# Layer 0's score products stacked along the contraction, probabilities kept where the stacked queries were

**Profile.** One profiled execution on the slowest core, in us unless ns is written; L12 is line 12 of the kernel. 1 busy time (PEld: TensorE's weight loads), 2 busy tenths in 40 slices (PEclk: granted clock), 3 DMA queues, 4 the chain that ended last, 5 costly groups with the idle time before them and its releaser, 6 DMA issues.

```text
span 763.3 us, 11000 instructions
## 1 busy us (share of the span) xinstructions
PE 678.1 (89%) x4150; PEld 470.8 (62%) x4150; DVE 342.7 (45%) x606; ACT 271.6 (36%) x512; POOL 96.6 (13%) x89
## 2 busy tenths in 40 slices
PE   3998899999999898899999898899999898888795
PEld 2765666766656666575656666575657566565363
DVE  5624551737543424436543424346552434345603
ACT  1223334343145342342244343432244343332061
POOL 5502300230010011050010002050010003000000
PEclk9889899999989999999989999999989999998787
DMA  8743110010000031010000031010000030000002
GB/s 240 188 105 123 50 52 1 20 52 2 1 1 1 0 111 52 21 52 1 1 2 0 1 110 52 20 53 1 1 1 1 1 110 11 1 11 1 0 1 69
DMA packets 22445, 29.04 MB, mean 38 GB/s; under 512 B 10979, under 2 KB 14227, under 8 KB 22400
## 3 DMA queue, kind: packets, MB, share of 16 engines
q1 hardware_dynamic: 20816, 22.57, 10.5%
q0 software_dynamic: 1584, 5.80, 2.3%
HBM read 17.16 MB, written 9.60 MB: 35 GB/s over the span
## 4 chain that ended last, share of the span: by engine, by line
issue 50%; PE 27%; DVE 10%; POOL 8%; ACT 2%; DMA 2%; POOLq 0%; SPq 0%; DVEq 0%; ACTq 0%
PE bank L1045 18%; PE bank L991 2%; POOL XL L539 2%; PE bank L1273 2%; DVE cmax L926 1%; DMA loaded_Wq<-in_Wq 1%; POOL CAS_sb L506 1%; POOL KB0L_sb L506 1%; POOL KB0H_sb L506 1%; DVE nmax L883 1%; POOL XH L542 1%; DVE PO L902 1%; DVE o L846 1%; DVE nmax L817 1%; PE bank L1121 1%
## 5 line engine op out<-in xcount | busy, mean ns | idle before, releaser
L608 ACT ACTIVATE P<-bank 128x512 f32<-128x512 f32 x80 | 45.7, 596 | 114.4 <-PE bank L1126 80.7
L680 ACT ACTIVATE PO<-bank 128x384 f32<-128x384 f32 x128 | 54.5, 497 | 47.8 <-PE bank L1045 47.5
L926 DVE TENSOR_REDUCE cmax<-bank 128x1 f32<-128x512 f32 x96 | 59.6, 680 | 24.5 <-PE bank L1045 24.5
L1273 PE MATMUL bank<-PO,X1N_sb 128*64 128x192 f32 x512 | 58.3, 368 | 0.0
L817 DVE TENSOR_REDUCE nmax<-bank 128x8 f32<-128x512 f32 x64 | 40.4, 685 | 23.6 <-PE bank L1045 23.5
L1273 PEld LDWEIGHTS bank<-PO,X1N_sb 128*64 128x64 f32 x512 | 36.2, 151 | 16.6 <-issue 9.8
L1045 PE MATMUL bank<-nmaxT,ones_sb 128*128 128x512 f32 x112 | 45.4, 405 | 0.0
L1045 PE MATMUL bank<-GS_sb,CAS_sb 96*128 96x512 f32 x96 | 37.7, 465 | 5.2 <-DVE cmax L926 4.2
L863 DVE SCALAR_TENSOR_TENSOR X_sb<-bank,bo_sb,X_sb 128x512 f32<-128x512 f32 x24 | 17.8, 749 | 53.9 <-PE bank L1045 53.9
L1045 PE MATMUL bank<-CAS_sb,GS_sb 97*128 97x384 f32 x128 | 39.1, 408 | 3.0 <-DMA CAS_sb<-cmaxT 2.3
L1045 PE MATMUL bank<-PO,V_sb 128*128 128x512 f32 x80 | 37.2, 606 | 3.8 <-ACT PO L651 2.1
(11 more groups left out here) (171 smaller groups left out, 1341.5 us busy)
## 6 DMA issues: line engine op xcount, KB each, us to landing
X_sb<-in_xT POOLq DMA_DIRECT2D x6, 768.0 KB, 4.9
out_T<-x1T SPq DMA_DIRECT2D x8, 512.0 KB, 2.9
X_sb<-in_xT SPq DMA_DIRECT2D x2, 768.0 KB, 10.5
scratch_V<-early_V SPq DMA_DIRECT2D x1, 1280.0 KB, 6.8
V_sb<-scratch_V SPq DMA_DIRECT2D x4, 320.0 KB, 3.4
GS_sb<-q1H SPq DMA_DIRECT2D x16, 64.0 KB, 2.0
out_T<-x1T SPq DMA_DIRECT2D x8, 128.0 KB, 2.9
KT<-scratch_KT SPq DMA_DIRECT2D x4, 192.0 KB, 2.7
```

The source lines that it names most:

```text
L608: R0.read(nc.scalar.activation(P0[:, i % SLOTS], R0.bank("sT", s, i)[:], ACT.Exp, scale=SCALE0), "sT", s, i)
L680: R1.read(nc.scalar.activation(PCA[:, n % CSLOTS], R1.bank("csT", p, kt)[:, 0:PC], ACT.Exp, scale=SCALE1), "csT", p, kt)
L926: R1.read(nc.vector.tensor_reduce(cmax2[:, m, s:s + 1], R1.bank("cmax", m, s)[:], axis=AX.X, op=ALU.max), "cmax", m, s)
L1273: last = nc.tensor.matmul(sums1[64 * i:64 * i + 64, 0:C], X1N[:, kt, head:head + 64], PCA[:, n % CSLOTS, C * i:C * i + C], start=(kt == 0) ...
```

**Timings so far.**

| what | value |
|---|---|
| median of 3 runs | 764.3 us |
| the profiled execution | 765.18 us, span 763.3 us |
| TensorE matmuls (PE) | 678.1 us, 89% of the span, x4150 |
| VectorE (DVE) | 342.7 us, 45% |
| ScalarE (ACT) | 271.6 us, 36% |
| GpSimd (POOL) | 96.6 us, 13% |
| mean granted TensorE clock | 0.942 of full speed |

**Task.**

```python
q = (hidden_states @ Wq).reshape(B, Sq, HEADS, head_dim).transpose(0, 2, 1, 3)
k = (encoder_hidden_states @ Wk).reshape(B, Skv, HEADS, head_dim).transpose(0, 2, 1, 3)
v = (encoder_hidden_states @ Wv).reshape(B, Skv, HEADS, head_dim).transpose(0, 2, 1, 3)
scores = jnp.einsum('bhqd,bhkd->bhqk', q, k) / jnp.sqrt(jnp.asarray(head_dim, q.dtype))
probs = jax.nn.softmax(scores, axis=-1)
out = jnp.einsum('bhqk,bhkd->bhqd', probs, v)
out = out.transpose(0, 2, 1, 3).reshape(B, Sq, H) @ Wo + bo
x = out + residual                     # layer 0
...
hs = _mha(query, keyt, valt)           # layer 1, 8 heads
ca_hs1 = _mha(ca_q1, residual, residual)
ca_hs2 = _mha(ca_hs1 @ Wq, ca @ Wk_ca, ca @ Wv_ca)
return (hs + ca_hs2) @ Wout + b_out + residual
```

**Modification.**

- The high keys, high keys again and low keys of a pair stand on partitions 0 to 95 of one tile, KS0, with the table for the maxima on partitions 96 to 115. The queries' high, low and high parts and the maxima stand on the same partitions of QS0. One product over 116 rows gives the scores of a pair.
- QS0 is filled by DMAs from the sync engine's queue: 30 per half for the queries (64 KB each) and three that copy the maxima to pairs 1 to 9; ScalarE writes those of pair 0. Nine DMAs per batch gather the keys, which GpSimd then masks with one instruction (three masked low-key instructions are gone).
- The exponential of pair p is written over QS0's pair p, which has been read by then. All ten pairs' probabilities stay until the end of the half, where all value products and sums now are.
- Layer 1's split of its input uses layer 0's XH and XL. The orders START and STEADY are rewritten. The first loads are issued in three parts, the second after the keys of layer 0 are stored, the third after the first half's stacking.

```diff
-ATTEND0 = ([("sT", 0), ("sT", 1), ("sT", 2), ("sT", 3)], [("sT", 4), ("sT", 5), ("pv", 0)],
-           [("sT", 6), ("sT", 7)], [("sT", 8), ("sT", 9), ("pv", 1)], [("pv", 2)])
+ATTEND0 = ([("sT", 0), ("sT", 1), ("sT", 2)], [("sT", 3), ("sT", 4)], [("sT", 5), ("sT", 6)], [("sT", 7), ("sT", 8)],
+           [("sT", 9)], [("pv", 0), ("pv", 1), ("pv", 2)])
+
+
+SEG = [slice(0, 32), slice(32, 64), slice(64, 96)]
+SHIFT = slice(96, 96 + H0)
+SPREAD = [1, 3, 6, PAIRS0]
 
 
...
+START = [("clear",), ("load_first", 0), ("keys", 0), ("store_keys",), ("load_first", 1), ("split_query",),
+         ("split0", 0, 0), ("load0", 0),
+         ("blocks0", 0), ("project0", 0, 0, 0), ("project0", 0, 0, 1), ("project0", 0, 0, 2), ("load_first", 2),
+         ("values0_of", 0),
+         ("tables", 0), ("split_weights", 0, "Wo0"), ("maxima0", 0, 0, 0), ("split0", 0, 1), ("keys", 1),
+         ("maxima0", 0, 0, 1), ("context_keys",), ("maxima0", 0, 0, 2), ("maxima0", 0, 0, 3), ("shift0", 0, 0),
+         ("tokens_split",), ("context_queries",), ("context_values", 0), ("attend0", 0, 0, 0), ("attend0", 0, 0, 1),
+         ("values0_of", 1), ("attend0", 0, 0, 2), ("context_values", 1), ("attend0", 0, 0, 3), ("values0_of", 2),
+         ("context_values", 2), ("attend0", 0, 0, 4), ("values0_of", 3), ("context_values", 3), ("attend0", 0, 0, 5),
...
+LOADS_OF = LOADS[0:6], LOADS[6:8], LOADS[8:]
...
+        KS0 = loaded("KS0_sb", "ones0", [P, PAIRS0, P])
...
+        KT0, KTS = sb("KT0", [P, 3, NK]), sb("KTS", [96, PAIRS0, NK])
+        mKS = sb("mKS", [96, 2])
+        nmaxT0 = sb("nmaxT0", [P, HALF], F32R)
+        KB0H = sb("KB0H_sb", [P, H0, NK], F32R)
+
+        QS0 = loaded("QS0", "P0", [P, PAIRS0, HALF])
+        P0 = home["P0"]
         V0 = sb("V0_sb", [P, F])
         XH, XL = sb("XH", [P, 3, HALF], F32R), sb("XL", [P, 2, HALF], F32R)
...
-        P0 = sb("P0", [P, SLOTS, HALF])
...
-        X1H, X1L = sb("X1H", [P, 3, HALF], F32R), sb("X1L", [P, 2, HALF], F32R)
+        X1H, X1L = XH, XL
...
+            def store_keys():
+                sp.wait_ge(fill_read, KEY_FILLS)
+                for part in range(2):
+                    sp.dma_start(scr["KT"][0, :, part], kT[0][part][:].bitcast(F32)).then_inc(keys_stored, 16)
+
+            def load0(b):
+                if isinstance(b, int) and b == 0:
+                    sp.wait_ge(keys_stored, 2 * 16)
+                else:
+                    R0.wait_before(sp, b, 0)
+                    sp.dma_start(KT0[:], keys_of(b, 0)[:, 0]).then_inc(pack0_here, 16)
+                    sp.dma_start(V0[:], scratch("V0", b)).then_inc(pack0_here, 16)
+                for seg, part in zip(SEG, (0, 0, 1)):
+                    k = keys_of(b, 0)[:, part].rearrange("(j i) t k -> i t j k", j=GROUP)
+                    for t in range(3):
+                        n = len(pairs_of(t))
+                        sp.dma_start(KTS[seg, GROUP * t:GROUP * t + n], k[:, t, 0:n]).then_inc(pack0_here, 16)
+
+            def project0(b, s, t):
+
+                R0.wait_read(sp, b, "q", s, t)
+                for j, p in enumerate(pairs_of(t)):
+                    r = slice(32 * j, 32 * j + 32)
+                    lo = q0L[r, t] if t < 2 else q0H[64 + 32 * j:96 + 32 * j, t]
+                    for seg, x in zip(SEG, (q0H[r, t], lo, q0H[r, t])):
+                        sp.dma_start(QS0[seg, p].bitcast(F32), x.bitcast(F32)).then_inc(stack_here, 16)
+
+            def shift0(b, s):
+                sp.wait_ge(shift_ready, b * 2 + (s + 1))
+                for here_, i, j in zip(shift_here, SPREAD, SPREAD[1:]):
+                    sp.dma_start(QS0[SHIFT, i:j].bitcast(F32),
+                                 nmaxT0[SHIFT].bitcast(F32).unsqueeze(1).to_broadcast([H0, j - i, HALF]))\
+                        .then_inc(here_, 16)
 
             def store_context():
                 sp.wait_ge(fill_read, 2 * KEY_FILLS + 1)
-                for layer in range(2):
...
+                for i, (dst, x, y) in enumerate(key_blocks(KB0H, hi, mKB0, tiles0)):
+                    nc.gpsimd.tensor_tensor(dst, x, y, ALU.mult).then_inc(blocks0_ready, 1)
+                    pool.wait_ge(blocks0_ready, b * 4 + (i + 1))
+                if isinstance(b, int) and b == 0:
+                    pool.wait_ge(pack0_here, 9 * 16)
+                nc.gpsimd.tensor_tensor(KS0[0:96].rearrange("r p (h k) -> r p h k", h=2),
+                                        KTS[:].unsqueeze(2).to_broadcast([96, PAIRS0, 2, NK]),
+                                        mKS[:].unsqueeze(1).unsqueeze(3).to_broadcast([96, PAIRS0, 2, NK]), ALU.mult)\
+                    .then_inc(blocks0_ready, 1)
+                pool.wait_ge(blocks0_ready, b * 4 + 4)
...
-                R0.read(nc.scalar.copy(nmaxT0[0:H0], R0.bank("maxT", s)[0:H0]), "maxT", s)
+                nc.scalar.copy(nmaxT0[SHIFT], R0.bank("maxT", s)[SHIFT]).then_inc(shift_ready, 1)
+                R0.read(nc.scalar.copy(QS0[SHIFT, 0], R0.bank("maxT", s)[SHIFT]), "maxT", s)
...
-                        if i % GROUP == 0:
-
-                            act.wait_ge(sums0_done, u * 4 + (i // GROUP + 1))
-                        R0.read(nc.scalar.activation(P0[:, i % SLOTS], R0.bank("sT", s, i)[:], ACT.Exp, scale=SCALE0),
+                        if i == 0:
+
+                            act.wait_ge(sums0_done, u * 4 + 1)
+                        R0.read(nc.scalar.activation(P0[:, i], R0.bank("sT", s, i)[:], ACT.Exp, scale=SCALE0),
                                 "sT", s, i)
 
...
-                    last = nc.tensor.transpose(R0.bank("maxT", s)[0:H0, P * qt:P * qt + P], nmax0[:, qt], ident[:])
+                    last = nc.tensor.matmul(R0.bank("maxT", s)[SHIFT, P * qt:P * qt + P], nmax0[:, qt], ident[:],
+                                            start=True, stop=True)
...
+                    pe.wait_ge(stack_here, (u * 3 * PAIRS0 + 3 * PAIRS0) * 16)
+                    pe.wait_ge(blocks0_ready, b * 4 + 4)
...
-                    t = p // GROUP
-                    kh = KB0H[:, 2 * p:2 * p + 2].rearrange("p h k -> p (h k)")
-                    kl = KB0L[:, 2 * p:2 * p + 2].rearrange("p h k -> p (h k)")
-
-                    parts = ([(kh, q0H[:, t]), (kh, q0L[:, t]), (kl, q0H[:, t])] if t < 2 else
-                             [(kh, q0H[:, t]), (kl, q0H[:, t])])
-                    products(R0, b, ("sT", s, p), P, parts + [(ones0[:, p], nmaxT0[:])])
+                    if p in SPREAD:
+                        pe.wait_ge(shift_here[SPREAD.index(p)], u * 16 + 16)
+                    products(R0, b, ("sT", s, p), P, [(KS0[0:SHIFT.stop, p], QS0[0:SHIFT.stop, p])])
...
                         last = nc.tensor.matmul(R0.bank("pv", s, t)[32 * j:32 * j + 32], V0[:, 32 * p:32 * p + 32],
-                                                P0[:, p % SLOTS], start=True, stop=True)
+                                                P0[:, p], start=True, stop=True)
...
```

More of the change, by code:

```diff
@@ L62 @@
 FT = [P, P, F - 2 * P]
-SLOTS = 4
 CTILES = PAIRS1 * KT
@@ L160, in ring1_order @@
     yield from (("fin", s, t) for s in range(2) for t in range(3))
-START = [("clear",), ("load_first",), ("keys", 0), ("split_query",), ("split0", 0, 0), ("blocks0", 0),
[5 rows of a table removed]
-         ("context_values", 3), ("store_context",), ("split_weights", 1, "W1"), ("attend0", 0, 0, 3),
[5 rows of a table removed]
-         ("maxima0", 0, 1, 3), ("naturals", 0, 0, 0), ("naturals", 0, 0, 1), ("naturals", 0, 0, 2),
[1 row of a table removed]
+START = [("clear",), ("load_first", 0), ("keys", 0), ("store_keys",), ("load_first", 1), ("split_query",),
[7 more added lines that the diff above has]
+         ("context_values", 2), ("attend0", 0, 0, 4), ("values0_of", 3), ("context_values", 3), ("attend0", 0, 0, 5),
+         ("store_context",), ("split_weights", 1, "W1"), ("split_weights", 2, "W2"),
[6 rows of a table added]
          ("maxima1", 0, 0, 3), ("attend0", 0, 1, 0), ("shift1", 0, 0), ("attend0", 0, 1, 1), ("scores1", 0, 0, 0),
[2 rows of a table removed]
[2 rows of a table added]
          ("reciprocals0", 0, 1), ("normalize0", 0, 1), ("split_o0", 0, 1), ("normalize1", 0, 0), ("split_o1", 0, 0),
@@ L197 @@
          ("output1", 0, 0, 1), ("output1", 0, 0, 2)]
-STEADY = [("handover", 0, 1), ("load_x", 1, 0), ("load0", 1), ("blocks0", 1), ("project1", 0, 1, 0),
-          ("project1", 0, 1, 1), ("split0", 1, 0), ("project1", 0, 1, 2), ("naturals", 0, 1, 0),
+STEADY = [("handover", 0, 1), ("load_x", 1, 0), ("load0", 1), ("project1", 0, 1, 0),
+          ("project1", 0, 1, 1), ("project1", 0, 1, 2), ("split0", 1, 0), ("blocks0", 1), ("naturals", 0, 1, 0),
           ("naturals", 0, 1, 1), ("naturals", 0, 1, 2), ("naturals", 0, 1, 3), ("maxima1", 0, 1, 0), ("load_x", 1, 1),
[2 rows of a table removed]
[2 rows of a table added]
@@ L203 @@
           ("scores1", 0, 1, 2), ("scores1", 0, 1, 3), ("maxima0", 1, 0, 0), ("maxima0", 1, 0, 1),
[4 rows of a table removed]
[L208 to L216, removed]
@@ L217 @@
```

(97 more changed lines are left out.)

**Predicted.** TensorE was taken to bound the kernel where the change acts: 764 - 52 (matmuls) + 4 (start) + 4 (stacking) + 4 (VectorE and ScalarE) = 724 us, with a range of 706 to 744 us.

**After the run.** New time over old: 1.032, so slower.

The changed kernel takes 789.84 us (median of 4 runs, 783.89 to 791.79) against 763.88 us for the kernel before beside it (median of 4, 763.21 to 766.62): 1.032 times as long, with a 95% interval of 1.026 to 1.038. It is slower by 26 us where 40 us of gain were forecast.

The account below looks back on a forecast made before the run.

Parts of the forecast that it names:

- forecast gain of 52 us: Layer 0's scores, eight halves: 224 matmuls removed, each weighing 0.23 us on TensorE's path, 52 us in all.
- the 4 that were priced: First batch: less work hides the stacking copies and the context loads wait behind the stored keys, an estimated 4 us.
- the 4 us allowed for VectorE and ScalarE: Layer 0's thinner scores: three banks will not hide every reduction, nor the exponentials; 4 us in all.
- the 4 us allowed for stacking: Steady loop: waits of 0 to 1 us per half for the copies, some for spreading the maxima; 4 us in the sum.
- 224 matmuls go, 28 per half: Layer 0's scores: 28 of 38 matmuls per half go; 80 high-by-low, 64 low-by-high and 80 shift products.
- one stretch: The 45 us from 344 to 389 us, layer 0's scores interleaved with channel maxima: matmuls cover 41.87 us, VectorE 28.83.
- 30 copies per half are hidden in the loop: Steady loop: 18 us of copy issue per half, mostly hidden behind 20 to 25 us of projections, maxima and layer 1 work.
- the context loads wait behind the stored keys: First batch: these loads are delayed behind the stored keys, part of the 4 us estimated for the start.
- The named way to a slower kernel: Every half: copies arrive late, losing 8 us each, 64 us in all, ending about 776 us; 7% for slower by over 0.5%.

**Why the prediction was wrong.**

The main cause of the slower time is the order of one DMA queue in the first batch. The change issues the copies that the first scores need behind eight loads that nothing needs yet, on the same sync engine; TensorE stood still there for 19.2 us, once. With those loads issued after the copies, and nothing else changed, the kernel took 770.9 us in place of 789.8; with the first loads of layer 1 issued ahead of the second half's stacking copies as well, 767.0 us. That is 23 of the 26 us. The second cause is that the forecast gain of 52 us was only about half there to begin with: the same 224 matmuls taken out of the old kernel (its scores leave out the low parts and the maxima), with no copies and no new order, gave 736.4 us, 28 us less than the 764.5 us beside it.

The forecast of 724 us was 66 us too low, and by these runs 37 us of that are the start (41 us for the 4 that were priced), 20 us the matmuls (28 us for 52, less the 4 us allowed for VectorE and ScalarE) and 9 us the loop (507.7 us for the 495.0 us of the thinned old kernel, less the 4 us allowed for stacking).

Split at the copy of the channel maxima, which comes once per batch, the profiled executions read as follows (us; the remaining 41 to 42 us are the same in all; in the kernel with three broad copies all pairs' scores come from the first pair's queries):

| kernel | span | to the first mark | first to fourth mark |
|---|---|---|---|
| before | 763.3 | 214.0 | 507.7 |
| before, less 224 matmuls | 734.8 | 198.2 | 495.0 |
| the change, two queue positions mended, three broad copies for thirty | 756.2 | 210.2 | 504.4 |
| the change, two queue positions mended | 764.3 | 218.2 | 504.4 |
| the change | 788.7 | 239.4 | 507.7 |
| the change, 224 matmuls put back | 826.4 | 256.6 | 528.4 |

Point by point:

- **That 224 matmuls go, 28 per half: right, but not the whole count.** The groups with the low keys and the low queries are gone from the trace, and 80 of 112 shift products. But PE has 3958 matmuls for 4150, only 192 fewer: the transposes of the maxima, now written as matmuls onto partitions 96 to 115, are 64 instructions for 32. Those of one half took 0.60 us before and 1.04 us after, 0.44 x 8 = 3.5 us in all that the prediction left out.
- **That each is worth 0.23 us on the path, 52 us in all: wrong in size, by nearly half.** Taken out of the old kernel they were worth 28 us; put back into the changed one (every stacked product issued four times, three times for the last two pairs) they cost 40 us, 829.6 for 789.8. The distance between starts prices a matmul only where TensorE neither waits nor changes its clock. From one mark to the next an iteration of the old kernel took 174.7 us at a mean clock of 0.96 with PE idle for 14.4 us. With the matmuls gone it took 168.4 us at 0.93 with 16.4 us idle. As 2(1 - 0.96) x 174.7 = 14 us and 2(1 - 0.93) x 168.4 = 24 us, some 10 us more were spent at 1.2 GHz, where half as much gets done: by this estimate 5 us were lost to the clock and 2 to idling, of 13.
- **That VectorE, ScalarE and the three banks take 4 us: far too small, because the prediction read one mean clock of 1.00 in one stretch and never priced the clock.** In the change an iteration has a clock of 0.91 and 18.0 us idle. That is 31 us at 1.2 GHz for 14, so an estimated 9 us were lost to the clock and 3.6 to idling, and these 12.6 us are nearly the iteration's whole gain of 13: 173.8 us for 174.7. About half of the loss is there in the thinned old kernel too. The idle time is seen where the scores used to cover VectorE. Just before the first scores of a batch PE now waits for VectorE, which splits layer 1's output before it reduces the maxima, and what comes behind the wait is slow (timeline of the change: start, duration, instruction, idle time):

```profile
386.06 1.90 DVE L975 TENSOR_TENSOR q1L<-PO,q1H 128x512 fp32r<-128x512 f32 x3 [0.69 <-ACT q1H L728]
387.88 2.48 DVE L989 TENSOR_REDUCE cmax<-bank 128x1 f32<-128x512 f32 x4
...
388.62 0.79 PE L1107 MATMUL bank<-GS_sb,CAS_sb 96*128 96x512 f32 x1 [2.25 <-DVE cmax L989]
...
389.21 1.53 PE L1107 MATMUL bank<-QS,KS_sb 116*128 116x512 f32 x3
390.53 1.48 PE L1107 MATMUL bank<-q1H,W2H 128*128 128x512 f32 x3
391.81 1.34 PE L1107 MATMUL bank<-q1H,W2L 128*128 128x512 f32 x3
392.99 0.86 PE L1107 MATMUL bank<-q1L,W2H 128*128 128x512 f32 x3
```

  Three products take 1.53 and 1.48 us behind the wait of 2.25 us, and 0.86 us again 4 us later. That this wait is what lowers the clock is argued from its place and was not isolated. At the same place before the change four pairs' scores, sixteen matmuls, stood between the normalization and the output product, and no wait for the channel maxima was over 0.4 us in the whole span. The Trainium skill, "TensorE: Matmul & The Clock Gate", Part 1, gives 427 ns from start to start for 512 columns at 1.2 GHz and 216 ns at 2.4 GHz. The trace is near both: the three products that start at 389.21 us are followed by the next at 390.53 us, 0.44 us for each, and at full clock it is 0.23 us.
- **That 30 copies per half are hidden in the loop: right for their time of issue.** With three copies of the same bytes in place of thirty, from the first mark to the fourth the kernel took 504.4 us in both forms. No wait of PE in the loop ends with a stacking copy. What the bytes themselves cost was not tried.
- **That the start costs 4 us: wrong, and the step that turned the sign.** The start of the change is 239.4 us, 41.2 us longer than that of the thinned old kernel. 21.1 us of them are the two queue positions (239.4 to 218.2), and 8.1 us lie between thirty issues and three (218.2 to 210.2), of which the medians bear out 5 us (767.0 to 762.2) and the ratios 7 us. The remaining 12.0 us were not taken apart. With the loads issued behind the copies PE was idle for 18.9 us less up to the first mark (43.9 for 62.8 us), so the wait of 19.2 us is all but gone. The prediction priced the copies by their own 0.60 us each and added "the context loads wait behind the stored keys"; it did not list what else the rewritten START puts into the same queue, and ahead of what. The Trainium skill, "DMA: Bandwidth & Descriptors", Queues, rings and completion order, says that each DMA engine consumes the descriptors of a queue in ring order. The trace agrees with it in direction: issued at 49.84 us behind the loads the first copy landed 17.55 us later, and issued ahead of them the wait for it ended 2.7 us after its issue began (47.24 to 49.92 us).
- **The named way to a slower kernel, 8 us lost in every half to late copies: not what happened.** Late transfers kept TensorE waiting for 19.2 + 8.1 = 27 us at two places before the loop, and nowhere in it.

What stays open is what the new order and the copied bytes do in the loop. With the two queue positions mended and the copies' issue cut to a tenth, the loop is still 9.4 us longer than the thinned old one (504.4 for 495.0). With the removed matmuls put back, where both have the same count of score products, the changed loop is 21 us longer than the old one (528.4 for 507.7 us), of which the doubled transposes are about 2 us. It is not the time of issue, and the place of the value products was not shown to matter: with those back among the scores the kernel took 769.8 us, within the noise of 767.0. Whether it is the place of the channel maxima and of the output products, the shared tile of both layers' inputs, or the bytes themselves was not tried. It is also open why 17.55 us were needed behind loads of 1.2 MB, since the DMA engines moved only 117 GB/s on average between 45 and 70 us.

**What to carry to other kernels.**

When a change adds transfers to a queue, write down the whole sequence of that queue for the first pass, with what each entry is needed for. One group of loads ahead of its time cost 19 us here, as much as 80 matmuls of 512 columns, and moving it cost nothing. When work is taken from the engine that bounds the kernel, price it twice, at the distance between starts and at half of that: without it TensorE can stand idle longer and run longer at its lower clock (in the loop 0.93 for 0.96 here), and 28 of 52 us was what it was worth here even with nothing added.

**What the runs showed of the hardware.**

- The clock is a cost of its own that differs between passes of the same loop. With the value products among the scores, two iterations with the same 959 matmuls took 168.4 us at 0.95 and 175.9 us at 0.89. The changed kernel's four runs, 783.9 to 791.8 us, order by their mean clocks of 0.895 to 0.873.
- A stall shows in the clock, during it above all. While TensorE stood still from 48.2 to 67.4 us of the changed kernel the granted clock was 0.50, in the 12.6 us behind that 0.82, and from 100 to 120 us 1.00. From 40 to 80 us PE is busy for 19.04 us at a mean clock of 0.69 (the clock is the third number from the end):

```profile
40.00:80.00 40.00, 19.04 (x69) 12.64 (x70) 9.09 (x27) 6.99 (x13) 2.97 (x2) 0.69 0.29 84
```

- Filling TensorE with the removed matmuls again did not restore its clock: 0.92 and 0.93 in two iterations, where the iterations of before the change, with the same count of score products, were at 0.96.
- A copy of 32 x 512 numbers from SBUF to SBUF takes the sync engine mostly 0.59 to 0.64 us in a row of such copies and lands 2.0 us after its issue (median). Three copies ten times as large each moved the same bytes, landed 8.3 to 10.2 us after their issue (medians), and took 4.8 us off the kernel's median.
